# More levels in three of the four sign ladders that round the feed-forward part of a transformer layer

**Profile.** The page is one execution under the profiler, slowest core; times in us unless marked ns, Lnnn a source line. Parts: engine busy times, 40 slices in busy tenths (PEclk is TensorE's granted clock), DMA queues, the critical chain, the costliest instruction groups (busy, mean ns, idle before and its releaser), DMA issues.

```text
span 8564.3 us, 41499 instructions; the slowest of 8 cores (8550.5 to 8564.3 us)
## 1 busy us (share of the span) xinstructions
PE 2947.3 (34%) x7440; PEld 844.8 (10%) x7440; DVE 2945.6 (34%) x4681; ACT 2383.0 (28%) x3513; POOL 60.9 (1%) x116
## 2 busy tenths in 40 slices
PE   4434444444344444444445611111123311111233
PEld 1110000000111100000001200000001100000000
DVE  3331111111133211111111157777732377777522
ACT  1112222222211222222221034444421144444311
POOL 0000000000000000000000000000000000000000
PEclk7665555555566555555555555555556655555566
DMA  2110000000211100000001110000022200000122
GB/s 56 37 43 11 12 12 20 20 20 20 43 37 42 35 20 20 20 20 20 20 24 43 56 42 6 8 6 8 10 58 85 74 6 8 6 8 6 39 82 76
DMA packets 137712, 252.75 MB, mean 30 GB/s; under 512 B 14322, under 2 KB 57458, under 8 KB 137460
## 3 DMA queue, kind: packets, MB, share of 16 engines
q1 hardware_dynamic: 85748, 153.59, 5.9%
q10 hardware_dynamic: 42752, 86.00, 3.4%
q0 software_dynamic: 8960, 10.49, 0.8%
HBM read 216.47 MB, written 39.85 MB: 30 GB/s over the span
## 4 chain that ended last, share of the span: by engine, by line
DVE 31%; PE 28%; ACT 18%; issue 11%; DMA 7%; DVEq 3%; ACTq 1%; POOL 0%; SPq 0%; POOLq 0%
ACT psbt L390 9%; PE pCp L414 8%; DVE c_et L624 7%; PE pSp L381 7%; DMA w2st<-w2bf 4%; DVE c_rft L624 3%; PE pPp L320 3%; DVEq L84 3%; PE pWp L527 3%; PE pMp L800 2%; PE pPp L341 2%; ACT c_at L616 2%; ACT sqscrt L189 2%; PE pZp L445 1%; DVE psbt L402 1%
## 5 line engine op out<-in xcount | busy, mean ns | idle before, releaser
L390 ACT ACTIVATE psbt<-pSp,biasmatt 128x512 bf16<-128x512 f32 (+3 forms) x1280 | 797.3, 623 | 2306.4 <-PE pSp L381 1866.1
L414 PE MATMUL pCp<-psbt,Vsb 128*65 128x512 bf16 (+3 forms) x1280 | 694.0, 542 | 1661.2 <-ACT psbt L390 921.6
L770 PE MATMUL pMp<-xlT2t,w1st 128*128 128x512 bf16 x1024 | 367.6, 537 | 2009.0 <-ACT c_ut L643 2006.8
L402 DVE TENSOR_TENSOR psbt<-psbt,maskst 128x128 bf16<-128x128 bf16 x512 | 115.1, 225 | 2548.9 <-ACT psbt L390 2548.9
L616 ACT ACTIVATE c_at<-c_et,ladct 128x512 f32<-128x512 f32 x864 | 607.4, 719 | 532.1 <-DVE c_et L711 190.8
L381 PE MATMUL pSp<-Qsb,Ksb 64*128 64x512 bf16 (+3 forms) x1280 | 690.3, 539 | 2.0 <-DVE biasmatt L367 2.0
L624 DVE SCALAR_TENSOR_TENSOR c_et<-c_at,c_et 128x512 f32<-128x512 f32 x864 | 598.3, 693 | 254.6 <-ACT c_at L616 227.0
L800 PE MATMUL pMp<-w2st,hqt 128*128 128x512 bf16 x1024 | 376.8, 512 | 633.2 <-DMA w2st<-w2bf 632.1
L189 ACT ACTIVATE sqscrt<-xstaget,statst 128x1024 f32<-128x1024 f32 x112 | 128.5, 1147 | 1147.3 <-DVE statst L184 1147.3
L414 PEld LDWEIGHTS pCp<-psbt,Vsb 128*65 128x65 bf16 x1280 | 166.6, 130 | 2189.4 <-issue 2189.4
L616 ACT ACTIVATE c_at<-c_rft,ladct 128x512 f32<-128x512 f32 x384 | 269.6, 719 | 292.2 <-DVE c_rft L667 245.9
(11 more groups left out here) (87 smaller groups left out, 2952.0 us busy)
## 6 DMA issues: line engine op xcount, KB each, us to landing
w2st<-w2bf ACTq DMA_DIRECT2D x256, 256.0 KB, 2.7
xstaget<-x_full SPq DMA_DIRECT2D x64, 512.0 KB, 3.3
wstgt<-w SPq DMA_DIRECT2D x64, 512.0 KB, 4.4
xstaget<-x_my SPq DMA_DIRECT2D x48, 512.0 KB, 3.7
xstaget<-x2scr SPq DMA_DIRECT2D x32, 512.0 KB, 4.5
w1st<-w1bf SPq DMA_DIRECT2D x64, 256.0 KB, 2.7
w1bf<-wstgbt SPq DMA_DIRECT2D x32, 256.0 KB, 2.7
w2bf<-wstgbt SPq DMA_DIRECT2D x32, 256.0 KB, 2.5
```

Of the source, the lines that this page charges most:

```text
L390: io.activation(out=psb[PB][:, C0:512], in_=pS[PB][:, C0:512], func=AF.Exp, bias=biasmat[:, KT:KT + 1], scale=0.125), sem="s")
L414: io.matmul(pC[:, C0:512], Vsb[HH][:, KT * 65:KT * 65 + 65], psb[PB][:, C0:512], start=(KT == 0), stop=(KT == KM - 1)), sem="t")
L770: tm = op("tensor", lambda io, cc=c, HF=half, BUF=buf: io.matmul(pM[HF][:, 0:512], w1s[BUF][:, cc * 128:(cc + 1) * 128], xlT2[:, cc * 1024 ...
```

**Old kernel.**

| what | value |
|---|---|
| time, median of 3 runs | 8570.71 us (8566.85 to 8570.84) |
| profiled execution, its own time | 8565.8 us |
| its span on the slowest core (core 0) | 8564.3 us |
| spans of the 8 cores | 8550.5 to 8564.3 us |
| TensorE, VectorE, ScalarE busy | 2947.3, 2945.6, 2383.0 us |
| mean granted TensorE clock | 0.561 |

**Computes.**

```python
def float2fix(x, bits):
    s = 2.0 ** bits
    return round(x * s) / s

def pwlin_gelu_basic(x):       # 33 breakpoints of the exact GELU on [-4, 4]
    xq = float2fix(x, 8)
    y = interp(xq, _PWL_X, _PWL_Y)
    y = where(xq > 4, xq, where(xq < -4, 0, y))
    return float2fix(y, 8)

h = float2fix(einsum('bsd,df->bsf', x, w1) + b1, 8)    # x [4, 4096, 1024], w1 [1024, 4096]
h = float2fix(pwlin_gelu_basic(h), 8)
out = float2fix(einsum('bsf,fd->bsd', h, w2) + b2, 8)  # w2 [4096, 1024]

x = x + layernorm(attention(layernorm(x)))
x = x + layernorm(ffn(layernorm(x)))
```

**Patch.** Three ladders become longer: `hA` from 4 to 5 levels (a level of 16 in front), `h3n` from 2 to 4 (8 and 4 in front), `h4n` from 3 to 5 (16 and 8 in front). The ladder `hB` stays. The offset in the conversion to an integer ahead of each of these ladders is changed to its first level, the later constants absorb the changed sum of the levels, and the host's table `ladc` has 17 used columns in place of 12. No other instruction is added or removed.

```diff
--- before.py
+++ after.py
@@ -148,7 +148,7 @@
         op("vector", lambda io: io.memset(onesc[:], 1.0))
         op("vector", lambda io: io.memset(onescf[:], 1.0))
         for col, val in ((0, 1e-5), (1, -7.125), (2, -6.875), (3, 64.5),
-                         (4, 8192.5), (5, -0.244140625)):
+                         (4, 8192.5), (5, -0.220703125)):
             op("vector", lambda io, C=col, VV=val: io.memset(cbias[:, C:C + 1], VV))
         for hh in range(8):
             op("vector", lambda io, h=hh: io.memset(
@@ -631,10 +631,10 @@
             return K
 
         LADDER_COLS.update({
-            "hA": [0, 1, 2, 3],
-            "hB": [4, 5, 6],
-            "h3n": [7, 8],
-            "h4n": [9, 10, 11],
+            "hA": [0, 1, 2, 3, 4],
+            "hB": [5, 6, 7],
+            "h3n": [8, 9, 10, 11],
+            "h4n": [12, 13, 14, 15, 16],
         })
 
         def ffn_chain(ft):
@@ -648,7 +648,7 @@
             G["pP_sfree"] = t_u
             wait("vector", "s", t_u)
             op("vector", lambda io: io.tensor_scalar(
-                out=c_ti[:], in0=c_u[:], scalar1=1.0, scalar2=-8.0,
+                out=c_ti[:], in0=c_u[:], scalar1=1.0, scalar2=-16.0,
                 op0=ALU.mult, op1=ALU.add))
             drain("vector")
             op("vector", lambda io: io.tensor_copy(out=c_tf[:], in_=c_ti[:]))
@@ -657,7 +657,7 @@
                 out=c_e[:], in0=c_tf[:], scalar=-1.0, in1=c_u[:],
                 op0=ALU.mult, op1=ALU.add), sem="v")
             drain("vector")
-            sign_peel(c_e, c_a, [8, 4, 2, 1], "hA")
+            sign_peel(c_e, c_a, [16, 8, 4, 2, 1], "hA")
             op("vector", lambda io: io.tensor_scalar(
                 out=c_ti[:], in0=c_u[:], scalar1=1.0 / 64, scalar2=-4.0,
                 op0=ALU.mult, op1=ALU.add))
@@ -676,7 +676,7 @@
                 out=c_rf[:], in0=c_rf[:], in1=c_e[:], op=ALU.subtract))
             drain("vector")
             op("vector", lambda io: io.tensor_scalar(
-                out=c_rf[:], in0=c_rf[:], scalar1=1.0, scalar2=-216.5,
+                out=c_rf[:], in0=c_rf[:], scalar1=1.0, scalar2=-208.5,
                 op0=ALU.mult, op1=ALU.add))
             drain("vector")
             wait("scalar", "v", t_z)
@@ -703,7 +703,7 @@
                 scale=256.0), sem="s")
             wait("vector", "s", t_u2)
             op("vector", lambda io: io.tensor_scalar(
-                out=c_ti[:], in0=c_u[:], scalar1=1.0, scalar2=-2.0,
+                out=c_ti[:], in0=c_u[:], scalar1=1.0, scalar2=-8.0,
                 op0=ALU.mult, op1=ALU.add))
             drain("vector")
             op("vector", lambda io: io.tensor_copy(out=c_tf[:], in_=c_ti[:]))
@@ -712,7 +712,7 @@
                 out=c_e[:], in0=c_tf[:], scalar=-1.0, in1=c_u[:],
                 op0=ALU.mult, op1=ALU.add), sem="v")
             drain("vector")
-            sign_peel(c_e, c_a, [2, 1], "h3n")
+            sign_peel(c_e, c_a, [8, 4, 2, 1], "h3n")
             t_ca = op("vector", lambda io: io.tensor_tensor(
                 out=c_a[:], in0=c_u[:], in1=c_e[:], op=ALU.subtract), sem="v")
             drain("vector")
@@ -827,7 +827,7 @@
                         bias=cbias[:, 4:5], scale=256.0), sem="s")
                     wait("vector", "s", t_u3)
                     op("vector", lambda io: io.tensor_scalar(
-                        out=c_ti[:], in0=c_u[:], scalar1=1.0, scalar2=-4.0,
+                        out=c_ti[:], in0=c_u[:], scalar1=1.0, scalar2=-16.0,
                         op0=ALU.mult, op1=ALU.add))
                     drain("vector")
                     op("vector", lambda io: io.tensor_copy(out=c_tf[:], in_=c_ti[:]))
@@ -836,13 +836,13 @@
                         out=c_e[:], in0=c_tf[:], scalar=-1.0, in1=c_u[:],
                         op0=ALU.mult, op1=ALU.add), sem="v")
                     drain("vector")
-                    sign_peel(c_e, c_a, [4, 2, 1], "h4n")
+                    sign_peel(c_e, c_a, [16, 8, 4, 2, 1], "h4n")
                     op("vector", lambda io: io.tensor_tensor(
                         out=c_a[:], in0=c_u[:], in1=c_e[:], op=ALU.subtract))
                     drain("vector")
                     op("vector", lambda io: io.tensor_scalar(
                         out=lntmp[:], in0=c_a[:], scalar1=1.0 / 256,
-                        scalar2=-31.986328125, op0=ALU.mult, op1=ALU.add))
+                        scalar2=-31.939453125, op0=ALU.mult, op1=ALU.add))
                     drain("vector")
                     ln_stats(lntmp[:], D)
                     ln_apply(lntmp[:], wosum[:])
@@ -911,7 +911,8 @@
             qshift[:, h * NG + g] = -MSHIFT - SLOPES[h] * qref / 8.0
     ladc = np.zeros((128, 64), dtype=np.float32)
     col = 0
-    for levels in ([8, 4, 2, 1], [256, 128, 64], [2, 1], [4, 2, 1]):
+    for levels in ([16, 8, 4, 2, 1], [256, 128, 64], [8, 4, 2, 1],
+                   [16, 8, 4, 2, 1]):
         K = 0.0
         for c in levels:
             ladc[:, col] = -(c + K)
```

**Forecast.** The prediction took a serial chain alternating between ScalarE and VectorE as the bound where the change acts. 224 levels x 1.71 us = 383 us (328 chains, 55 epilogues); 8571 + 383 = 8954 us, range 8940 to 8970.

**Effect.** New time over old: 1.0446, so slower.

| | before | after |
|---|---|---|
| time, median of 8 runs | 8568.5 us (8560.8 to 8570.8) | 8948.7 us (8944.8 to 8956.2) |
| ratio, 95% interval | | 1.0446 (1.0434 to 1.0457) |
| span of the slowest core in the profile | 8564.3 us | 8949.9 us |
| mean granted TensorE clock of that core | 0.561 | 0.558 |

A forecast was written before the change was run, and what follows sets the result against it.

The forecast's parts named there:

- The price of a level: Ladders on ScalarE and VectorE: each added level costs 1.71 us, from two against four levels and the epilogue's three.
- Both terms: Added levels on the path: 192 in 64 chains (hA, h3n) cost 328 us, 32 in 16 epilogues (h4n) 55 us.
- The strongest way to the other side: Added levels run while the chain waits for TensorE or a transfer anyway; time stays 8571 us; within 0.2% given 0.01.
- The small term: w2 matmuls: a longer pause ahead of each pair may shift their granted clock, some 10 us either way.
- a serial chain that alternates between ScalarE and VectorE: Bound where the change acts: a ladder's next instruction waits for the last one's write; only tile halves overlap.

**Why the prediction was right.**

**The main cause.** A level is a sign pass on ScalarE and an update on VectorE, each in two halves of 512 columns, and each level needs what the one before wrote. The change adds 224 levels to the feed-forward part, and each costs 1.71 us in a chain that nothing else overlaps. The two stages in which 32 hidden tiles each are rounded hold 192 of them and grew by 327.7 us on core 0 (1.707 us each). The two stages of w2 matmuls and epilogues hold 32 and grew by 55.5 us in the mean of the cores (1.73 us each). The measured 380 us (ratio 1.0446, 1.0434 to 1.0457) stand against a forecast of 383 us, 8949 us against 8954 us.

**The price of a level** was read as the difference between ladders of two, three and four levels in the trace before, and not as the duration of its instructions. It held for ladders that had become longer: five levels took 9.30 us, four had taken 7.58 us. A reader who had added up the four instructions of a level (two passes of 0.72 us, two updates of 0.69 us) would have said 2.82 us and 632 us in all; one who took VectorE's two updates alone (0.693 us each), 1.39 us and 310 us. The differences hold the overlap and the gaps without having to explain them.

**Both terms hold apart.** With the epilogue's ladder alone made longer the kernel grew by 56.4 us (forecast 55), with those of the hidden tiles alone by 331.8 us in one run (forecast 328). The first figure has an interval of about 44 to 70 us, so it bears out the size of that term and not its last few us.

**Nothing hid a level.** The strongest way to the other side was that the chain waits for TensorE or a transfer anyway. The matmuls with w1 waited 2322.3 us for ScalarE after the change and 2006.8 us before it, 315.5 us more for 328 us of added levels: they already ran in the chain's shadow, and the shadow grew. The first tile of each of the two blocks has no tile before it to wait for, and 62 tiles with three added levels each give 62 x 3 x 1.71 = 318 us.

**The small term** was the clock of the w2 matmuls, given as 10 us either way. On core 0 the granted clock of these two stages was 0.65 and 0.65 before, 0.64 and 0.66 after, and the stages grew by 31.4 and 26.0 us where the levels ask for 27.3 us each. These stages also moved by 7 us in the mean of the cores in a kernel in which they were not touched. So much scatter is there, and no effect of a longer pause can be read from it, in size or direction; whether there is one stays open.

**What sets the 1.71 us** the prediction did not ask; it called the ladder a serial chain that alternates between ScalarE and VectorE, in which each instruction waits for what the last one wrote. That picture is not borne out, though the sum didn't depend on it, since it took the price of a level as measured. VectorE sets the pace alone: two updates of 0.693 us, each with 0.16 us for a drain and a wait instruction, 2 x 0.853 = 1.706 us. With ScalarE's passes left out for 224 levels the kernel took 8942.6 us, ratio 1.0444, the same as the full change within some 15 to 20 us, where a pace set by the round trip (sign, update and the handoff each way) would have saved some 180 us. With the drains inside the ladders left out it took 8832.0 us, ratio 1.0313, and a level 1.61 us, now limited by the round trip: 0.72 us sign, 0.69 us update and about 0.10 us for each of the two handoffs.

The Trainium skill, "VectorE: DVE Perf Modes", section "The TRN2 errata", gives (N+151)/0.96 ns for a float32 `tensor_tensor`, which for 512 columns is 691 ns; the trace has 693 ns for the `scalar_tensor_tensor` of the ladder, so it agrees closely. The same page, in the section "The DRAIN you can't avoid", found no extra cost for a semaphore behind each operation of a chain of copies, and says that an operation which isn't held starts before the pipe of the one before it has emptied. An overlap is there: two updates without a drain between them took 1.31 us, less than 2 x 0.693 us. That the semaphore is free does not carry over to a wait instruction behind a written-out drain: with its sign long there the gap was 0.16 us, and 0.09 to 0.10 us where the drain stood without a wait.

**What to carry to other kernels.**

Price a repeated step by the difference between a longer and a shorter sequence of it in the trace, measured to the first instruction behind the sequence, and multiply by the count; then look for an engine that could hide it. In a ping-pong between two engines, ask which of them has gaps that no wait on the other explains: only that side's instructions, and the drains between them, are worth shortening, until the round trip takes over. Here that was soon: of the 1.71 us of a level only 0.10 us could go before the round trip of 1.61 us was the limit.

**What was not expected of the hardware.**

A drain between two independent updates cost more than its own gap of 0.10 us. It removed their overlap as well: the second update started 0.85 us behind the first with it and about 0.62 us without it, where one update lasts 0.69 us. The 0.62 us need not be VectorE's own limit: the second sign pass began 0.63 us behind the first, at 7418.24 and 7417.61 us, and the spacing of ScalarE's passes may have set that of the updates. And leaving out all of ScalarE's work for 224 levels changed the time by less than the measurement resolves (ratios 1.0444 and 1.0446), because the wait instruction and the drain on VectorE stayed.
